# The mask activation of a graph kernel: adjacency read in order, regrouped columns written with a stride

**Profile.** How to read it: one execution, slowest core, us unless ns; L and a number is a source line. 1 busy time by engine, 2 the same in 40 slices (tenths; PEclk the granted TensorE clock), 3 DMA queues, 4 the chain that set the end, 5 groups by cost and what they waited for, 6 DMA issues and landing times.

```text
span 4709.5 us, 39197 instructions
## 1 busy us (share of the span) xinstructions
PE 2669.4 (57%) x10076; PEld 1758.4 (37%) x10076; DVE 2918.8 (62%) x6428; ACT 1472.7 (31%) x1490; POOL 3507.6 (74%) x3204
## 2 busy tenths in 40 slices
PE   1322245665655566655566665566665556665589
PEld 1111133443433344433344433344443334443456
DVE  5454456676666676666666666666666667666655
ACT  3111233233333232333232333332333323233234
POOL 5777777777777777777777777777777777777730
PEclk6555566777776777766677766677776677776789
DMA  7444455545555545555555555554555554544420
GB/s 264 158 148 159 168 173 182 186 158 187 184 177 193 172 165 192 173 179 197 168 184 175 175 177 195 171 194 160 184 181 184 189 175 160 187 166 152 146 105 32
DMA packets 228380, 809.25 MB, mean 172 GB/s; under 512 B 59461, under 2 KB 60362, under 8 KB 207818
## 3 DMA queue, kind: packets, MB, share of 16 engines
q0 software_dynamic: 153600, 419.64, 28.3%
q1 hardware_dynamic: 56298, 321.92, 18.7%
q10 hardware_dynamic: 18432, 67.12, 3.5%
HBM read 690.99 MB, written 119.54 MB: 172 GB/s over the span
## 4 chain that ended last, share of the span: by engine, by line
POOL 74%; issue 21%; PE 3%; DMA 1%; DVE 0%; ACT 0%; POOLq 0%; SPq 0%; DVEq 0%; ACTq 0%
POOL near L459 74%; PE acc L1293 2%; PE pen L1282 0%; PE pen L1279 0%; DMA nmask_dram<-nm_t 0%; DMA table_dram<-near 0%; DMA adj_i<-in_adj_dram 0%; DVE near L821 0%; ACT near L665 0%; PE bank L1264 0%; ACT lin L539 0%; ACT nm_t L506 0%; POOLq L456 0%; PE bank L1234 0%; PE acc L1256 0%
## 5 line engine op out<-in xcount | busy, mean ns | idle before, releaser
L459 POOL DMA_INDIRECT near<-table_dram,idx x3200 | 3507.4, 1096 | 1012.1 <-issue 974.5
L821 DVE TENSOR_TENSOR near<-near 128x3072 f32<-128x3072 f32 (+3 forms) x512 | 866.0, 1691 | 1140.8 <-DMA near<-table_dram,idx 1127.5
L1293 PE MATMUL acc<-hid,wgt 128*128 (+1 forms) x4096 | 1035.4, 411 | 48.4 <-ACT wgt L544 46.1
L1293 PEld LDWEIGHTS acc<-hid,wgt 128*128 128x128 f32 x4096 | 828.8, 207 | 183.2 <-issue 49.9
L1226 PE MATMUL bank<-cst,h_q 128*128 128x128 f32 x256 | 87.5, 445 | 1297.3 <-DVE agg L824 1283.1
L614 ACT ACTIVATE h_t<-bank 128x512 f32<-128x512 f32 x128 | 76.4, 597 | 1730.9 <-PE bank L1228 1730.9
L1226 PEld LDWEIGHTS bank<-cst,h_q 128*128 128x128 f32 x256 | 36.9, 203 | 1347.5 <-DVE agg L824 1098.4
L1234 PE MATMUL bank<-w_sb,h_t 128*128 128x256 f32 x1024 | 481.3, 651 | 98.0 <-ACT h_t L614 98.0
L506 ACT ACTIVATE nm_t<-adj_i,big_c 128x2048 bf16<-128x2048 int32 x128 | 498.9, 3946 | 4.6 <-DMA adj_i<-in_adj_dram 4.6
L909 DVE SCALAR_TENSOR_TENSOR wgt<-pen,a_slope,lin 128x512 f32<-128x512 f32 x512 | 362.0, 745 | 178.8 <-PE pen L1282 151.6
L539 ACT ACTIVATE lin<-a_b,a_rise 128x512 f32<-128x512 f32 x468 | 318.4, 718 | 460.2 <-DVE wgt L909 437.6
(11 more groups left out here) (143 smaller groups left out, 2322.7 us busy)
## 6 DMA issues: line engine op xcount, KB each, us to landing
adj_i<-in_adj_dram SPq DMA_DIRECT2D x128, 1024.0 KB
nmask_dram<-nm_t ACTq DMA_DIRECT2D x128, 512.0 KB
nm_q<-nmask_dram SPq DMA_DIRECT2D x29, 2048.0 KB, 8.6
near<-table_dram,idx POOLq DMA_INDIRECT x3200
h_q<-table_dram SPq DMA_DIRECT2D x32, 512.0 KB, 3.7
x_q<-in_x_dram SPq DMA_DIRECT2D x32, 512.0 KB, 5.3
xmid_dram<-x_q SPq DMA_DIRECT2D x32, 512.0 KB, 3.2
o_q<-xmid_dram SPq DMA_DIRECT2D x32, 512.0 KB, 6.4
```

The lines of the kernel that those rows point to most:

```text
L459: pool.indirect_dma_start(out=near[:, t % 2, k, :], out_offset=None, in_=table, in_offset=bass.IndirectOffsetOnAxis(ap=idx[:, t, k:k + 1], ...
L821: nc.vector.tensor_tensor(rows[:, lo:count, :], rows[:, lo:count, :], rows[:, other:other + count, :], ALU.max).then_inc(mx_step, 1)
L1293: mm = nc.tensor.matmul(acc[:, t, 0:C + 1], wgt[:, c % 2, i * QR + t * P:i * QR + (t + 1) * P], hid[:, bass.ds(batch * NJ + j, 1), 0:C + 1 ...
```

**Old kernel.**

| | before |
|---|---|
| median of three executions | 4708.59 us |
| the profiled execution | 4711.32 us |
| its span | 4709.5 us |
| PE busy (matmul) | 2669.4 us (57%) |
| DVE busy | 2918.8 us (62%) |
| ACT busy | 1472.7 us (31%) |
| POOL busy | 3507.6 us (74%) |
| mask activation, 128 times | 498.9 us |
| chain that ended last | POOL 74%, issue 21%, PE 3% |

**Reference program.**

```python
# layer 0
h = jnp.maximum(_layernorm(x, axis=-1), 0.0)
mask = A != 0                                   # A is adj, int32
scores = jnp.where(mask, -jnp.arange(N), -inf)
vals, idx = jax.lax.top_k(scores, 25)
feats = jax.vmap(lambda x, i: x[i])(X, idx)     # gather 25 rows per node
agg = feats.max(axis=2)                         # with a fill for fewer than 25
out = relu(einsum('bnf,fo->bno', concatenate([X, agg], -1), W) + b)
x = x + out
# layer 1
h = jnp.maximum(_layernorm(x, axis=-1), 0.0)
attn = leaky_relu(attn1[:, :, None] + attn2[:, None, :], 0.2)
attn = jnp.where(mask > 0, attn, attn + NEG_INF)
out = einsum('bnm,bmo->bno', softmax(attn, -1), hidden) + bias
x = x + out
```

**Change tried.** The activation's two views swap their orders. Before, it walked its elements in the order of the output (q, t, r): it wrote neighbouring bf16 elements one after the other, and read every fourth int32 element. After, it walks in the order of the input (q, r, t): it reads neighbouring int32 elements, and writes each bf16 element 128 elements away from the one before. The values and where they lie are the same.

```diff
-                    by_tile = adj_i[:, u, :].rearrange("p (q r t) -> p q t r", q=QB, t=T)
-                    nc.scalar.activation(nm_t[:, u, :].rearrange("p (q t r) -> p q t r", q=QB, t=T), by_tile,
+                    in_order = adj_i[:, u, :].rearrange("p (q r t) -> p q r t", q=QB, t=T)
+                    nc.scalar.activation(nm_t[:, u, :].rearrange("p (q t r) -> p q r t", q=QB, t=T), in_order,
                                          ACT.Relu, bias=BIG_B, scale=-BIG).then_inc(nm_made, 1)
```

**Forecast.** The prediction took GpSimd, with its indirect DMAs and the gaps between them, to bound the kernel. It summed 4708.6 - 0 (steady) +/- 1 (start) to 4708 us, with a range of 4700 to 4716 us.

**Outcome.** New time over old: 1.0035, so close to no change.

The change makes the kernel slower: 4725.46 us in the median of eight executions (4721.1 to 4727.84), against 4707.74 us for the kernel before (4706.45 to 4710.87), a ratio of 1.0035 (95% interval 1.0024 to 1.0046). It was forecast to change nothing.

What follows compares the result with a forecast made beforehand.

Steps and rivals of the forecast that it cites:

- GpSimd bounds the kernel: Wherever the change acts: 3200 indirect DMAs (3507.4 us) plus gaps (974.5 us) make 4481.9 us, no gap waiting for another engine.
- The strided read is the likely half of a mask's cost: ScalarE masks: 3946 ns for 2048 elements, against 1.88 us for an activation copying 2048 contiguous elements.
- the likely cases: ScalarE masks: a free strided write gives about 1.9 us each, freeing some 260 us; one costing like the read changes nothing.
- The one case with a slower write: Loop, strongest way to slower: 15.8 us a mask exceeds VectorE's waiting by 12 us in 31 steps, about 5080 us.
- The start gives or takes a microsecond: Before the first gathers, which wait for the table's store: faster masks only lengthen ScalarE's 4.00 us idle; +/- 1 us.
- In the loop the masks are off the path: Steady loop: VectorE already waits 1127.5 us for gathered rows, 35 us per step, so the change gives 0 us.
- The one gather that the prediction cited: Loop: a gather issued while a mask runs takes 0.94 us, with no trace of the mask in it.

**Why the prediction was wrong.**

**What happened.** The change took 17.7 us more (4725.5 against 4707.7 us). Its strided write made a mask 9.5 us in place of 3.9 us. That had two effects on GpSimd, whose gathers set the pace: they began 9.4 us later, and they were 10.8 us longer in sum, because VectorE's folds (the maxima over gathered rows) fell on worse moments of the gathers. The longer masks moved the folds in two ways: ScalarE's results came later, so VectorE did, and the transfers that wait for a mask came to run beside the gathers' own, whose rows then landed late. With the strided write in the first two masks alone the kernel took 4717.7 us against 4708.7 us; with it in all the others, 4722.7 us.

**GpSimd bounds the kernel: right.** Its 3200 gathers and their gaps make up 4482 us before and 4493 us after, and no gap grew.

**The strided read is the likely half of a mask's cost: right, and it was the smaller question.** With both sides in order a mask took 1989 ns, so the read cost 1957 ns of 3946. But the prediction bounded the likely cases by a write that costs between nothing and what the read did. The write costs 7504 ns, nearly four times that. The one case with a slower write took four times the whole mask, 15.8 us, and asked only whether VectorE's 35 us of waiting per step would run out. At 9.5 us (22 us more per step) it did not run out, and the kernel was slower all the same.

**The start gives or takes a microsecond: wrong.** The prediction looked at it only for masks that get shorter, and only along the store of the table. It had the right row: ScalarE idled for 4.00 us between the first masks and the activations behind them. On the other path, that of the indices, the slack was smaller still: they were done 2.2 us before the first gather. A pair of masks that takes 10.8 us more overran both and held back the packing, the search for the indices (done at 46.4 us in place of 35.9 us) and so the first gather (47.5 us in place of 38.1 us). With two strided masks alone the first gather was at 47.8 us and the kernel 9.1 us slower: this half is shown.

**In the loop the masks are off the path, since VectorE waits 35 us per step: wrong, and this is the step that teaches most.** GpSimd waits for no other engine in the gaps between gathers, but its busy time holds stalls. Each of the 128 folds but the last, maxima with two operands in SBUF, lengthens three or so gathers: 0.95 us becomes 3.2, 1.5 and 1.4 us. That is 427 us of the 3507 us. The gather after the one in which a fold starts ends 0.81 us after the fold's first operation, so a fold costs 3.03 us where it starts with a gather and 4.16 us where it starts just ahead of the next. Folds that wait for rows which land on time start at one cheap place, some 0.28 us in. VectorE's waiting was thus not free slack: with rows on time it kept the folds in step with the gathers. After the change 54 folds did not wait, in place of 14, and 51, in place of 27, waited for rows that landed late, with other transfers on the DMA engines; 24 more than before started at 0.375 us or later. In sum the folds' stalls grew from 427 to 440 us, which covers the 10.8 us by which the gathers grew. The one gather that the prediction cited, 0.94 us beside a running mask, was true of masks, the strided ones included (0.96 us on average). But the gather that took 3.18 us beside a fold had started only 10.8 us before it.

That the stalls come from where the folds start, and the folds' places from long masks, is shown from three sides. With the old masks and small ordered activations that hold ScalarE for as long, the kernel took 4725.6 us and the gathers 3528.7 us, so it is not the strided writes themselves. With nothing changed but one 0.43 us operation before each fold it took 4742.3 us; with 1.0 us before each fold it took 4706.1 us, against 4706.6 us for the kernel before, measured alongside.

**What stays open.** How the 17.7 us divide is known to a few us only: 9.1 us with the first pair alone and 14.0 us with the rest alone sum to 23. How the loop's share divides between the late VectorE and the late rows was read from two traces and tested by no run: measured against 3.27 us a fold, the folds that did not wait cost 5.7 us more after the change, those with late rows 6.0 us more. The cause of the 3.1 us that the stretch after the last gather won in the profiled execution is open too.

**What to carry to other kernels.**

Where one side of a regrouping must be strided, price both: here every fourth int32 on the read side cost 2.0 us for 2048 elements, and bf16 written 256 bytes apart cost 7.5 us. An engine that bounds a kernel without ever waiting can still carry another engine's stalls inside its busy time: compare its longest instructions with its shortest before calling a change off the path. Look at the start apart from the loop, since slack that the loop has in plenty can be 2 to 4 us there. And when an activity gets longer, ask which transfers wait for it and what they will then collide with.

**What the runs showed of the hardware.**

- An activation of 128x2048 int32 into bf16 took 1989 ns with both sides in order, 3946 ns with the read at every fourth element, and 9493 ns with the write at every 128th: 3.7 ns more per element for that write. The Trainium skill, ScalarE: Activation LUTs, section "What ACT_TABLE_LOAD costs", gives about 280 ns + 0.833 ns per element for an activation with a pointer bias, an estimate of 1986 ns here; the ordered form agrees; the two others lie 1960 and 7507 ns above it.
- A gather issued by GpSimd while VectorE runs a 128x3072 maximum of two SBUF operands ended 0.81 to 0.83 us after the maximum did, in all 127 folds of the kernel before that had a gather beside them. VectorE's MAX8, with one SBUF input, did not do so: 108 gathers beside it took 0.955 us at most.
- The rows of a tile's last gather let the fold start 1.8 to 1.9 us after that gather's issue had ended in most cases of the kernel before, and up to some 6 us after it when other queues had packets on the DMA engines (27 folds before, 51 after).
- Starting the folds 0.4 us later cost 34 us, and starting them 1.0 us later nothing: work added to an engine with 1127 us of waiting moved the time by its place in a 1.25 us period, not by its amount.
